# Chosen rows by indirect DMA in the feed-forward stage of a decoder layer

### What does this kernel compute?

```python
weights = (x @ router_w)[..., 0] + router_b[0]
topv, topi = jax.lax.top_k(weights, k)          # k = 16
thr = topv[:, -1]
sel_mask = (weights > thr[:, None])
sel_idx = jnp.sort(topi[:, :kc], axis=1)        # kc = 15
x_sel = x[bidx, sel_idx]; pos_sel = position_ids[bidx, sel_idx]
w_sel = weights[bidx, sel_idx]; m_sel = m[bidx, sel_idx, sel_idx]
q, kk, v = rope(heads(rmsnorm(x_sel, ln1) @ wq), pos_sel), ...
a = softmax(q @ kk.T / np.sqrt(hd) + m_sel)
x1 = x_sel + (a @ v) @ wo
x2 = x1 + gelu(rmsnorm(x1, ln2) @ w1) @ w2
out = zeros_like(x).at[bidx, sel_idx].set(x2 * w_sel[..., None])
return out + x * (1.0 - sel_mask)[..., None]
...
x = x + ffn(layernorm(x), ...)
```

### Which lines change?

Each row of `x_rows` (formerly `x_all`) is 4 elements longer and holds, behind its 256 features, its rstd, mean, variance and position. While cross attention runs, SyncE stores finished rows to a scratch in HBM. The route phase and the feed-forward become one block. The chosen slots' rows are fetched from the scratch by 16 indirect DMAs issued by GpSimd: two for round 0, and fourteen for the other rounds, which land in the SBUF of the first 14 sequences after those have been stored. ScalarE scales the rows of a tile one round earlier, they are stored from there, and the treated slots are written over them in HBM by one indirect DMA per tile. The one-hot gathers and scatters on TensorE, the norms picked by matmul and the additions on VectorE go; the mask's matmuls stay. The sines and cosines of round 0 are computed ahead of it, the others within it.

```diff
 xattn_phase, SyncE:
+            def rows_stored(u, parity):
+                sp.wait_ge(rstd3_done, u + 1)
+                sp.wait_ge(kept_done, u + 1)
+                sp.dma_start(x_store.rearrange("(b t) d -> t b d", t=P)[:, bass.ds(u * 2, 2), :], x_rows[:, bass.ds(u * 2, 2), :]).then_inc(row_dma[parity], 16)
...
+                if stores:
+                    rows_stored(u - STORE_LAG, parity)
...
 tail_phase (was route_phase and ffn_phase), SyncE:
+            def kept(i):
+                for w in range(W2):
+                    done(sp, "z_a", i, w)
+                    first_row = (i * W2 + w) * ROWS_PER_TILE
+                    sp.dma_start(x_out.rearrange("b t d -> t b d")[:, bass.ds(first_row, ROWS_PER_TILE), :],
+                                 x_all[:, bass.ds(first_row, ROWS_PER_TILE), :]).then_inc(base_dma[w], 16)
             def body(i, last):
                 if not last:
                     slots_of(i + 1)
-                for w in range(W2):
-                    done(sp, "end_v", i, w)
-                    first_row = (i * W2 + w) * ROWS_PER_TILE
-                    sp.dma_start(x_out.rearrange("b t d -> t b d")[:, bass.ds(first_row, ROWS_PER_TILE), :],
-                                 x_all[:, bass.ds(first_row, ROWS_PER_TILE), :]).then_inc(out_dma[w], 16)
+                    kept(i + 1)
...
+            sp.wait_ge(top_done, 1)
+            sp.dma_start(scratch_idx.rearrange("(b r) -> b r", r=SLOTS), picked[:, 0]).then_inc(scratch_out, 16)
+            sp.wait_ge(scratch_out, 16)
+            slots_of(0)
+            kept(0)
             turns(body, sp)
 GpSimd:
+            eng.wait_ge(row_of_done, 1)
+            for w in range(W2):
+                eng.indirect_dma_start(first[:, w], None, x_store, bass.IndirectOffsetOnAxis(ap=row_of[:, 0, w:w + 1], axis=0)).then_inc(gathered[0], 16)
+            for w in range(W2):
+                eng.wait_ge(base_dma[w], 16)
+            for i in range(W2, tiles):
+                eng.indirect_dma_start(later[:, i - W2], None, x_store, bass.IndirectOffsetOnAxis(ap=row_of[:, 0, i:i + 1], axis=0)).then_inc(gathered[1], 16)
...
+            def scattered(i):
+                for w in range(W2):
+                    done(eng, "proc_v", i, w)
+                    eng.wait_ge(base_dma[w], i * 16 + 16)
+                    need(eng, out_dma[w], i * 16)
+                    settle(eng, pool_tally)
+                    eng.tensor_copy(now_row[:, w:w + 1], row_of[:, 1, bass.ds(i * W2 + w, 1)]).then_inc(S["now_p"], 1)
+                    done(eng, "now_p", i, w)
+                    settle(eng, pool_tally)
+                    eng.indirect_dma_start(x_out.rearrange("b t d -> (b t) d"), bass.IndirectOffsetOnAxis(ap=now_row[:, w:w + 1], axis=0),
+                                           xo[:, w, :], None, bounds_check=rows * P - 1, oob_is_err=False).then_inc(out_dma[w], 16)
             def body(i, last):
                 rms(i, 1, "ss2_v", "rs2_v", "rs2_p", "hn2_v")
                 if not last:
                     front(i + 1)
+                scattered(i)
 ScalarE:
                 copy("h2T_a", "h2T_ps", i, lambda w: flat(hT, w), lambda w: bank(w, 1, 0, D))
+                if not last:
+                    kept(i + 1, 0)
                 for w in range(W2):
                     ... Gelu of tile w
-                for w in range(W2):
-                    kept(i, w)
                 if not last:
+                    kept(i + 1, 1)
                     rows_turned(i + 1)
 VectorE:
             def layer_norm(i):
                 for w in range(W2):
-                    ... norms picked out of PSUM, rsx
-                    eng.tensor_scalar(xs[:, w, :], bank(w, 3, 0, D), rsx[:, w, 0:1], rsx[:, w, 1:2], ALU.mult, ALU.add).then_inc(S["xs_v"], 1)
+                    row = slot_rows(i, w)
+                    eng.tensor_scalar(xs[:, w, :], row[:, 0:D], row[:, MEAN:MEAN + 1], row[:, RSTD:RSTD + 1], ALU.subtract, ALU.mult).then_inc(S["xs_v"], 1)
...
+                if isinstance(i, int) and i == 0:
+                    angles(1, W2, tiles, later[:, :, POS:POS + 1])
...
-                    eng.tensor_tensor(sel_t[:, w], iota_f[:].unsqueeze(1).broadcast_to(shape), ...
...
-                    eng.tensor_scalar(xo[:, w, :], xo[:, w, :], r_in["w_sel"][:, bass.ds(tile(i, w), 1)], None, ALU.mult).then_inc(S["proc_v"], 1)
-                for half, (ready, finished) in enumerate((("scat_a_ps", "end_a_v"), ("scat_b_ps", "end_v"))):
-                    for w in range(W2):
-                        ...
-                        eng.tensor_tensor(x_rows, ps[:, w, 0:2].rearrange("p b n -> p (b n)"), x_rows, ALU.add).then_inc(S[finished], 1)
+                    row = slot_rows(i, w)[:, 0:D]
+                    eng.scalar_tensor_tensor(xo[:, w, :], xo[:, w, :], slot_w[:, 0, bass.ds(tile(i, w), 1)], row, ALU.mult, ALU.add).then_inc(S["proc_v"], 1)
 TensorE:
                 if not last:
-                    gather(i + 1, 0)
+                    for w in range(W2):
+                        mask_rows(i + 1, w)
...
-                if not last:
-                    gather(i + 1, 1)
...
-                for half, name in enumerate(("scat_a_ps", "scat_b_ps")):
-                    if half == 1 and not last:
-                        turn_rows(i + 1)
-                    ... scatter matmuls
+                if not last:
+                    turn_rows(i + 1)
```

More of the change, by code:

```diff
@@ L498 @@
 HD = D // HEADS
-VW = HD + 1
+ROW_W = D + 4
+RSTD, MEAN, VAR, POS = D, D + 1, D + 2, D + 3
 def xattn_weights(nc, ctx, hbm):
@@ L626, in up_to, with body @@
             return min(value, last) if isinstance(value, int) else value
+        STORE_LAG = 6
         @block.sync
         def _(sp):
-            def body(u, parity, last):
+            def rows_stored(u, parity):
+                sp.wait_ge(rstd3_done, u + 1)
+                sp.wait_ge(kept_done, u + 1)
+                sp.dma_start(x_store.rearrange("(b t) d -> t b d", t=P)[:, bass.ds(u * 2, 2), :], x_rows[:, bass.ds(u * 2, 2), :]).then_inc(row_dma[parity], 16)
+            def body(u, parity, stores):
                 need(sp, v_ps, u - 1)
                 sp.dma_start(cT[:, parity], hbm["ctx_turned"][bass.ds(u, 1)].rearrange("a p c r t -> p (a c) r t")).then_inc(ctx_dma[parity], 16)
-            run_units(sp, units, 0, body)
-            for load in loads_after:
-                load(sp)
+                if stores:
+                    rows_stored(u - STORE_LAG, parity)
+            for u in range(STORE_LAG):
+                body(u, u % 2, False)
+            with sp.Fori(STORE_LAG // 2, units // 2) as turn:
+                for parity in range(2):
+                    body(turn * 2 + parity, parity, True)
+            load_after(sp)
+            for u in range(units - STORE_LAG, units):
+                rows_stored(u, u % 2)
         LEAD, TAIL, DRAIN = 1, 1, 3
@@ L1067, with tail_weights @@
 PI = 3.1415925
[L1070 to L1075, removed]
+def tail_weights(nc, ctx, hbm, tiles):
+    shapes = {
+        "router_b": [P, 1], "iota_p": [P, 1], "own_turn": [P, ROWS_PER_TILE], "tile_of": [P, tiles],
+        "row_base": [P, 2, tiles], "inv_freq": [P, HD // 2],
+        "outside": [P, 32], "odd_scale": [P, 2], "mhalf": [P, 2]}
+    W = {name: ctx.enter_context(nc.sbuf_tensor("t_" + name, shape, F32)) for name, shape in shapes.items()}
+    W["router"] = ctx.enter_context(nc.sbuf_tensor("t_router", [P, D], F32))
+    W["dma"] = ctx.enter_context(nc.semaphore("t_w_dma"))
+    W["count"] = 16 * (len(shapes) + 1)
@@ L1077, in load @@
     def load(sp):
[L1078 to L1081, removed]
+        for name in shapes:
+            src = hbm["L0_ffn_router_b"].partition_broadcast(P) if name == "router_b" else hbm[name]
+            sp.dma_start(W[name][:], src).then_inc(W["dma"], 16)
@@ L1082, in route_weights, with tail_phase @@
+        sp.dma_start(W["router"][:], hbm["router"].partition_broadcast(P)).then_inc(W["dma"], 16)
     return W, load
-def route_phase(nc, hbm, rows, W, out, ln3_mean, ln3_dot, ident, scratch_idx, gla_sems):
+def tail_phase(nc, hbm, rows, W, x_rows, ln3_dot, ident, row_dma, row_count, x_store, x_out):
     tiles = rows // ROWS_PER_TILE
[L1089 to L1180, removed]
-            eng.tensor_scalar(keep[:], wt[:], top[:, SLOTS - 1:SLOTS], None, ALU.is_le).then_inc(top_done, 1)
-            c.link(eng.tensor_copy(pos_f[:], pos_i[:]))
-            eng.wait_ge(keep_ps, 1)
-            c.link(eng.tensor_tensor(out["end_scale"][:], psK[:, 0:rows], out["rstd"], ALU.mult))
-            eng.tensor_tensor(out["end_shift"][:], psK[:, 0:rows], out["shift"], ALU.mult)
-            c.link(eng.tensor_scalar(out["end_scale"][:], out["end_scale"][:], 1.0, None, ALU.add))
-            eng.wait_ge(scratch_in, 48)
-            eng.tensor_scalar(sel[:], idx_b[:], iota_p[:, 0:1], None, ALU.is_equal).then_inc(sel_done, 1)
-            c.link(eng.tensor_scalar(idx_c[:], idx_c[:], 1.0, None, ALU.add))
```

(180 more changed lines are left out.)

136 lines of the change are left out of this document (61 added, 75 removed).

### What does the profiler show before the change?

How to read it: one execution, slowest core, us unless ns; L and a number is a source line. 1 busy time by engine, 2 the same in 40 slices (tenths; PEclk the granted TensorE clock), 3 DMA queues, 4 the chain that set the end, 5 groups by cost and what they waited for, 6 DMA issues and landing times. The chain is left out here.

```text
span 1881.2 us, 75322 instructions
## 1 busy us (share of the span) xinstructions
PE 1676.8 (89%) x28428; PEld 1370.2 (73%) x28428; DVE 1468.4 (78%) x3142; ACT 1171.7 (62%) x2597; POOL 837.2 (45%) x1798
## 2 busy tenths in 40 slices
PE   6999999969999999999999999999983889999986
PEld 5888888857777777777777777777762677777775
DVE  5999999947999999999989999999974445555542
ACT  3666666637777777777777777777760233333332
POOL 4666666624555555555555555555540000000000
PEclk9999999979999999999999999999985889999997
DMA  5620000000000000000000000000002111111111
GB/s 145 174 82 0 0 0 0 0 13 23 19 18 17 17 17 17 17 17 17 17 17 17 17 17 18 21 17 17 21 1 65 45 50 48 47 47 47 47 45 46
DMA packets 58880, 59.22 MB, mean 31 GB/s; under 512 B 11137, under 2 KB 50114, under 8 KB 58690
## 3 DMA queue, kind: packets, MB, share of 16 engines
q1 hardware_dynamic: 58818, 58.35, 10.5%
HBM read 41.54 MB, written 16.79 MB: 31 GB/s over the span
## 5 line engine op out<-in xcount | busy, mean ns | idle before, releaser
L837 DVE TENSOR_REDUCE a_nmax<-a_psM 128x8 bf16<-128x1024 f32 x256 | 311.1, 1215 | 69.8 <-PE a_psM L973 69.7
L767 ACT ACTIVATE a_pT<-a_psE 128x1024 f32<-128x1024 f32 x256 | 248.1, 1022 | 45.2 <-PE a_psE L1001 38.8
L777 ACT ACTIVATE a_parts<-a_psO,a_half_rows 128x256 f32<-128x256 f32 x512 | 200.6, 474 | 80.7 <-PE a_psO L1013 80.7
L844 DVE RECIPROCAL a_rden<-a_parts 128x256 f32<-128x256 f32 x128 | 222.7, 1740 | 5.7 <-POOL a_parts L680 5.7
L1343 POOL TENSOR_SCALAR f_rs<-f_ss 128x1 f32<-128x1 f32 x32 | 6.1, 191 | 402.3 <-DVE f_ss L1517 335.0
L680 POOL TENSOR_TENSOR a_parts<-a_parts 128x512 f32<-128x512 f32 x128 | 162.1, 1267 | 25.8 <-ACT a_parts L777 25.8
L669 POOL TENSOR_SCALAR a_qz_bf<-a_qz 128x1024 bf16<-128x1024 f32 x64 | 66.8, 1044 | 236.9 <-ACT a_qz L737 212.3
L340 DVE TENSOR_TENSOR g_X<-g_X,g_fac 128x256 f32<-128x256 f32 (+1 forms) x384 | 153.4, 399 | 0.8
L995 PE MATMUL a_psE<-a_qz,a_kT 32*128 32x256 f32 x2048 | 148.6, 403 | 4.6 <-DVE x_all L859 0.5
L958 PE MATMUL a_psE<-a_w_v,a_cT 128*128 128x256 f32 x512 | 128.5, 394 | 25.4 <-ACT a_pT L767 25.4
L1023 PE MATMUL a_psE<-a_w_o,a_oT 128*128 128x256 f32 x512 | 141.8, 400 | 7.1 <-DVE x_all L859 5.0
(11 more groups left out here) (202 smaller groups left out, 3989.0 us busy)
## 6 DMA issues: line engine op xcount, KB each, us to landing
x_all<-in_x SPq DMA_DIRECT2D x64, 256.0 KB, 2.7
a_cT<-in_ctx_turned SPq DMA_DIRECT2D x64, 256.0 KB, 2.6
out_x<-x_all SPq DMA_DIRECT2D x16, 1024.0 KB, 5.5
f_w<-in_L_ffn_w SPq DMA_DIRECT2D x2, 1024.0 KB, 9.4
r_idx_b<-scratch_idx SPq DMA_DIRECT2D x1, 1024.0 KB, 4.8
f_idx_b<-scratch_idx SPq DMA_DIRECT2D x16, 64.0 KB, 6.4
a_w_q<-in_L_xattn_Wq SPq DMA_DIRECT2D x1, 256.0 KB, 3.4
a_w_k<-in_L_xattn_Wk SPq DMA_DIRECT2D x1, 256.0 KB, 3.8
```

Source lines behind the costliest of these rows:

```text
L767: eng.activation(pT[:, r, 2 * pair:2 * pair + 2], psE[:, 2 * pair:2 * pair + 2].rearrange("p q (k t) -> p q k t", k=4), ACT.Exp).then_inc( ...
L777: last = eng.activation(parts[:, odd, what], psO[:, odd * 2 * P:(odd + 1) * 2 * P], ACT.Copy, scale=half_rows[:, half:half + 1])
L837: eng.tensor_reduce(out, psM[:].rearrange("p q (k s) -> p q k s", k=4), AX.X, ALU.max, negate=True).then_inc(nmax_done, 1)
L844: eng.reciprocal(rden[:], parts[:, 0, 1]).then_inc(rden_done, 1)
```

### What were the times without the change?

| what | value |
|---|---|
| median of 3 runs | 1880.44 us (1874.73 to 1890.07) |
| profiled execution, its own time | 1883.03 us |
| span of the profile | 1881.2 us |
| TensorE busy (matmul) | 1676.8 us, 89% |
| VectorE busy | 1468.4 us, 78% |
| ScalarE busy | 1171.7 us, 62% |
| GpSimd busy | 837.2 us, 45% |
| mean granted TensorE clock | 0.95 |

### What was expected?

No engine alone was taken to bound the rounds, each one chain through TensorE, VectorE and ScalarE. Loop rounds 26 us less, last store 4, last round 4, start even: about 34 us less, 1846 us, range 1818 to 1870.

### What happened to the run time?

New time over old: 0.9776, so faster.

The kernel after takes 1838.63 us, the median of runs between 1838.03 and 1840.44 us; the kernel before took 1880.33 us beside it. The ratio is 0.9776, with a 95% interval of 0.9754 to 0.9799: faster by 42 us or 2.2%.

What follows compares the result with a forecast made beforehand.

Steps and rivals of the forecast that it cites:

- The scatter passes: Between the second feed-forward projection and the next query projection: two passes leave the chain, about 4 us less per loop round.
- The slot numbers: Choice waiting for its slot numbers behind the finished rows' store: 7.58 us transfer removed, about 3 us reaching the scores' softmax.
- The gathers, 1.7 and 1.3 us: Gathers leaving a loop round's chain: the first keeps the weighted sum waiting about 1.7 us, the second costs about 1.3 us.
- the clock, 5.5 us against them: TensorE in each round: without gathers filling its idle time the granted clock is slower, charged at 5.5 us per round.
- The loop rounds: Six loop rounds: each falls to about 43.5 us, 6 x 4.3 = 26 us less.
- The end: Behind the last round: the last store of 1 MB becomes two small scatters, 4 us less.
- The start: Ahead of round 0: shorter router block against fourteen GpSimd gathers standing before the first norm, set even.
- The rounds written out: First and last round: round 0 gains little, since its angles move into it; the last starts 4 us sooner.
- The other side: Indirect transfers occupy GpSimd 2 us or more, clock stays low: start loses 25 us, rounds gain nothing; slower by over 1%: 0.07.

### Why was the prediction right?

The prediction said 1846 us, 1818 to 1870 us, faster by over 1% with a chance of 0.76. Measured were 1838.6 us: 42 us less instead of 34. The terms of the loop rounds held; those of the end and of the rounds written out were too small.

**The main cause.** The scatter of the treated rows no longer stands between two rounds. Before, 16 matmuls with one-hot matrices (32 records of the trace) and four additions of VectorE came between the second projection of the feed-forward and the next query projection, 4.8 us; now the rows are written by an indirect DMA beside the chain, and 1.2 us are left. With the same matmuls and additions put back as load, and everything else as changed, the kernel took 1868.0 us instead of 1838.6, and a loop round 47.84 us, as much as before the change (47.77). So about 25 to 29 of the 42 us are this: 25.2 us from round 0 to round 7 in the traces, 29 us in the times. The spans of the two traces differ by 45 us; what the scatter leaves of them is 8.7 us between round 0 and round 7, 7.8 us behind that and 3.3 us ahead of it.

**The scatter passes, "about 4 us less" per round: right.** Between the second projection and the query projection 3.59 us are gone; with the same matmuls and additions put back, a loop round took 4.0 us more.

**The slot numbers, "about 3 us" at the softmax: right in size, and no gain by itself.** The softmax begins 1.33 us behind the start of the scores instead of 4.58 us. But with the slot numbers loaded early in the kernel before, and nothing else changed, a loop round fell by 1.3 us only and the kernel to 1875.2 us: the weighted sum then waited for the first gather, which still took 5.1 to 6.1 us. The two waits ended at one place, and taking one away showed the other.

**The gathers, 1.7 and 1.3 us, and the clock, 5.5 us against them: the 1.7 us and the clock right, the 1.3 us not shown.** The weighted sum begins 1.7 us sooner behind the softmax. From there to the second projection of the feed-forward a loop round takes 4.6 us more, with a granted clock of 0.50 until the first projection instead of 1.00. With matmuls of the gathers' number and size put back into the kernel after, whose result nobody reads, the weighted sum began 1.85 us later again, but the steps from it to the second projection took 5.0 us less: the granted clock of a round rose from 0.77 to 0.96, a loop round fell from 43.8 to 41.1 us and the kernel to 1826.5 us (0.9746 of the kernel before, where the change alone has 0.9776; these two intervals overlap, the lengths of the loop rounds do not). So in the loop rounds the gathers' leaving TensorE was a loss. The 1.3 us for the second gather are shown by no run: with a load in its place too, the 5.0 us came back. The clock's price of 5.5 us was judged by the last round of the kernel before, which has no gathers but also stands still four times for about 2 us; that it came within 1 us is in part luck. The slot numbers and the first gather, 5.0 us less, and the clock, 4.6 us more, nearly cancel in a loop round, and the scatter's 3.6 us are most of the 4.0 us that it gained.

The gathers did not keep the clock up, either: before the change it fell during the scores (0.87 in their 2.7 us ahead of the pause) and was 0.50 in the pause. The first gather ran without a gap for 5.3 us, and the clock came back within it, ahead of the weighted sum; without it, the clock stayed at 0.50 for 16 us and came back within the first projection.

**The loop rounds, "6 x 4.3 = 26 us": nearly right.** 3.96 us each for the five from round 1 to round 6.

**The end, 4 us less: too small.** From the last projection to the end of the span the time fell from 12.8 to 6.2 us: two indirect scatters of one tile each stand there instead of a store of 1 MB that waited for the scatter passes and the additions. The forecast only named the store; the passes and additions took 5.9 of the 12.8 us on the chain ahead of it. With them put back, but the rows still written by the indirect scatters, which do not wait for them, this stretch stayed at 6.2 us.

**The start, set even: no difference shown.** The kernel after begins the first projection of round 0 at 1499.6 us and the kernel before at 1502.9 us. But the kernel before with the slot numbers loaded early, which does the same work up to there, begins it at 1499.7 us, and the kernel after with the scatter passes put back, which also does the same as the kernel after up to there, at 1506.8 us. The fourteen gathers do stand ahead of the first norm, as said: on the chain of the kernel after they follow the first stores one by one, each 0.95 us of GpSimd and 0.30 us apart, 17 us in all, and the query projection of round 0 waits for the norm behind them. No run moved them behind that norm.

```profile
1436.11 7.65 DMA out_x<-x_rows
...
1444.56 0.94 POOL x_rows L1269
1445.80 0.95 POOL x_rows L1269
...
1460.83 0.95 POOL x_rows L1269
...
1465.39 6.32 PE f_ps L1571 x20
```

**The rounds written out, "round 0 gains little" and 4 us for the last: too small.** From round 0's first projection to round 1's the kernel gained 6.0 us, and from round 6's to round 7's 8.1 us. In the last round of the kernel before, four pauses of 1.9 to 2.3 us stand on the chain, in which TensorE waits for nothing that the profile shows, together 8.4 us; after the change two are left, together 3.1 us. Each of the four begins 0.2 to 0.5 us behind the start of a 16 KB packet on a DMA queue that the profile calls "instruction"; in the loop rounds the trace has no such packet, and their chain no such pause. So it is likely that TensorE waits there for its next instructions, in code that is written out and runs once. No run tried it, and why fewer of the pauses reach the chain after the change stays open.

**The other side, 1905 us with indirect transfers of 2 us or more each and no gain in the rounds, did not come:** an indirect transfer occupied GpSimd for about 1 us, and the rounds gained although their granted clock was low.

### What carries over to other kernels?

Matmuls that stand in another step's waiting time can be worth more than they cost: look at the granted clock of the stretch behind them before taking them away, and count what the following matmuls will take at the lower clock. Work that stands alone between two rounds of a chain, as the scatter here, was gained in full when it moved to a DMA; of a wait that ended where another one ended as well, little was gained without that other. When a whole stage is rebuilt, put single parts back as load: three runs told here that one part brought the gain and another one took some of it away.

### What did the runs show of the hardware?

In a loop round of the kernel after, TensorE's granted clock was 0.50 of full speed, its level of 1.2 GHz, through 16 us of steps: the weighted sum took 3.61 us at 0.50 and 2.34 us at 1.00, the output projection 3.66 and 1.86 us. The Trainium skill, "TensorE: Matmul & The Clock Gate", in the part on the HAM clock gate, says that a gate lets through half or all of the pulses depending on how busy TensorE has been, and that activity releases the throttle; the traces agree, with 0.50 and 1.00 in the stretches above.

I had not expected that the clock falls without a pause right ahead of it. With the gathers put back as load, TensorE was busy for 1.20 of 2.37 us in the stretch ahead of the scores, then without a gap through the scores and the load, and the clock still fell during these:

```profile
1651.10:1653.47 2.37, 1.20 (x10) 0.78 (x8) 2.02 (x5) 1.22 (x3) 0.00 (x0) 1.00 0.00 0
1653.47:1656.11 2.64, 2.64 (x257) 2.53 (x257) 2.09 (x5) 2.12 (x3) 0.00 (x0) 0.89 0.00 0
1656.11:1661.10 4.99, 4.99 (x23) 4.19 (x18) 4.88 (x9) 1.26 (x2) 0.00 (x0) 0.71 0.00 0
1661.10:1664.00 2.90, 2.90 (x262) 2.75 (x261) 0.97 (x4) 0.28 (x1) 0.00 (x0) 1.00 0.00 0
```

In the second row the 257 matmuls, 256 of them the scores' of 32 x 32, are shown as busy without a gap, and the clock was 0.89; in the third, the load, it was 0.71. What made it fall there was not tried. Of the indirect DMA: one of 128 rows of 1040 bytes occupied GpSimd for 0.95 us, and its data landed 2.7 us after the issue in the median; a scatter of 128 rows of 1 KB landed after 2.9 us.
